# Query and key split in two fp32r parts, with score products and maxima products in opposite halves of the array

### What does this kernel compute?

```python
IMAGES, HEADS, DIM_HEAD = 16, 8, 16
dots = einsum('bhid,bhjd->bhij', q, k) * DIM_HEAD ** -0.5      # 1024 x 1024 for each head
attn1 = softmax(dots, axis=-1)
out1 = einsum('bhij,bhjd->bhid', attn1, v)
```

### What was edited?

q and k are split in two fp32r parts instead of three bf16 parts. Three pairs of parts are stacked on 48 rows, with two rows of shift 50. Heads 0 and 1 of a group of four lie on partitions 0 to 63, heads 2 and 3 on partitions 64 to 127. The units of the maxima are taken in an order that alternates between the two halves, and the program of TensorE issues a score product and a maxima product by turns: in each step the scores read one half of the array and the maxima the other. ScalarE writes the high part of q and k beside the full value; GpSimd makes only the low part. The rows of ones are copied by DMA instead of being set by GpSimd. The lines that declare tiles and semaphores, and those that only pass a new argument on, are left out here.

```diff
@@ -35,9 +35,14 @@
 PIECES = 4
 PIECE = TOK // PIECES
 EDGE = 64
-PAIRS = 6
+
+
+PARTS, PAIRS = 2, 3
+LANES = 2
+LANE = P // LANES
+LANE_HEADS = GROUP // LANES
 SHIFT_ROW = PAIRS * DH
-STACK = SHIFT_ROW + 3
+STACK = SHIFT_ROW + PARTS
 X_BUFS = 4
 
 FIRST = 2
@@ -100,6 +105,14 @@
 
 DCT_X = (0, 0, 1, -1, 0, 3, 0, 2)
 DCT_Y = (0, 1, 0, -1, 3, 0, 2, 0)
+
+
+def max_unit(n):
+
+    g, i = divmod(n, GROUP_ROWS)
+    lane = i % LANES
+    of_lane, t = divmod(i // LANES, TILES)
+    return g * GROUP + lane * LANE_HEADS + of_lane, t
 
 
 def side_order():
...
@@ -250,15 +263,23 @@
         table_i = sb("table_i", [P, 2, BLOCKS], I32)
         ends_i = sb("ends_i", [P, EXPERTS], I32)
 
-        q_parts = sb("q_parts", [P, 3, TOK], BF16)
-        k_parts = sb("k_parts", [P, 3, TOK], BF16)
+        q_parts = sb("q_parts", [P, PARTS, TOK], F32R)
+        k_parts = sb("k_parts", [P, PARTS, TOK], F32R)
 
 
         big = sb("big", [P, 4 * HEADS * TOK // 2], F32R)
         BIG_Q = HEADS * TOK // 2
 
         def stack(n):
-            return big[0:STACK, n * BIG_Q:(n + 1) * BIG_Q].bitcast(BF16).rearrange("p (h t) -> p h t", h=HEADS)
+            return big[:, n * BIG_Q:(n + 1) * BIG_Q].rearrange("p (h t) -> p h t", h=HEADS // LANES)
+
+        def lane_of(h):
+            return h % GROUP // LANE_HEADS
+
+        def lane_rows(stk, h, rows):
+
+            at = lane_of(h) * LANE
+            return stk[at:at + rows, h // GROUP * LANE_HEADS + h % LANE_HEADS, :]
 
         q_stack = (stack(0), stack(2))
         k_stack = (stack(1), stack(3))
...
@@ -433,11 +456,13 @@
                        (b2_t[:, :], "b2_t"), (token[:, :], "token"), (block_no[:, :], "block"),
                        (starts[:, :], "starts"), (b_gate[:, :].rearrange("p (t e) -> p t e", t=TILES), "b_gate")]
         FROM_SP = 8
-        LATE_INC = 16 * len(late_consts)
+
+        ones_rows = [k_stack[n][lane * LANE + SHIFT_ROW:lane * LANE + STACK, :, :] for n in range(2) for lane in range(LANES)]
+        LATE_INC = 16 * (len(late_consts) + len(ones_rows))
         CONST_INC = 16 * len(consts)
-        ROWS_INC = PAIRS * 16
-        STACK_INC = 2 * 16
-        SHIFT_INC = 3 * 16
+        ROWS_INC = 2 * PARTS * 16
+        STACK_INC = 2 * LANES * 16
+        SHIFT_INC = PARTS * LANES * 16
         SENT_INC = TILES * 16
         X_LATER = list(range(X_BUFS, IMAGES))
         X_LATER[STREAM:STREAM] = list(range(FIRST, X_BUFS))
@@ -469,32 +494,34 @@
                 if k:
                     for g in range(GROUPS):
                         sp.wait_ge(stack_in[(k - 1) % 2][g], ((k - 1) // 2 + 1) * STACK_INC)
-                sp.dma_start(q_rows[0:3].rearrange("s p t -> p s t"),
-                             q_parts[:, 0:1, :].broadcast_to([P, 3, TOK])).then_inc(rows_out, 16)
-                sp.dma_start(q_rows[3:5].rearrange("s p t -> p s t"),
-                             q_parts[:, 1:2, :].broadcast_to([P, 2, TOK])).then_inc(rows_out, 16)
-                sp.dma_start(q_rows[5], q_parts[:, 2, :]).then_inc(rows_out, 16)
+                sp.dma_start(q_rows[0:2].rearrange("s p t -> p s t"),
+                             q_parts[:, 0:1, :].bitcast(F32).broadcast_to([P, 2, TOK])).then_inc(rows_out, 16)
+                sp.dma_start(q_rows[2], q_parts[:, 1, :].bitcast(F32)).then_inc(rows_out, 16)
                 sp.wait_ge(qk_split, 2 * k + 2)
-                sp.dma_start(k_rows[0:3].rearrange("s p t -> p s t"), k_parts[:, 0:3, :]).then_inc(rows_out, 16)
-                sp.dma_start(k_rows[3:5].rearrange("s p t -> p s t"), k_parts[:, 0:2, :]).then_inc(rows_out, 16)
-                sp.dma_start(k_rows[5], k_parts[:, 0, :]).then_inc(rows_out, 16)
+                sp.dma_start(k_rows[0:2].rearrange("s p t -> p s t"), k_parts[:, :, :].bitcast(F32)).then_inc(rows_out, 16)
+                sp.dma_start(k_rows[2], k_parts[:, 0, :].bitcast(F32)).then_inc(rows_out, 16)
 
             def load_stacks(k, g):
                 sp.wait_ge(rows_out, (k + 1) * ROWS_INC)
                 if k >= 2:
                     sp.wait_ge(score_ready, 2 * (k - 2) * STEPS + (g + 1) * STEPS)
-                heads = slice(g * GROUP, (g + 1) * GROUP)
-                for stk, rows in ((q_stack, q_rows), (k_stack, k_rows)):
-                    by_row = rows.rearrange("s (d h) t -> (s d) h t", h=HEADS)
-                    sp.dma_start(stk[k % 2][0:SHIFT_ROW, heads, :],
-                                 by_row[:, heads, :]).then_inc(stack_in[k % 2][g], 16)
+                for lane in range(LANES):
+                    first_head = g * GROUP + lane * LANE_HEADS
+                    for stk, rows in ((q_stack, q_rows), (k_stack, k_rows)):
+                        by_row = rows.rearrange("s (d h) t -> (s d) h t", h=HEADS)
+                        sp.dma_start(stk[k % 2][lane * LANE:lane * LANE + SHIFT_ROW,
+                                                g * LANE_HEADS:(g + 1) * LANE_HEADS, :].bitcast(F32),
+                                     by_row[:, first_head:first_head + LANE_HEADS, :]).then_inc(stack_in[k % 2][g], 16)
 
             def load_shift(k, g):
                 sp.wait_ge(max_split, 2 * k + g + 1)
-                for j in range(3):
-                    sp.dma_start(q_stack[k % 2][SHIFT_ROW + j:SHIFT_ROW + j + 1, g * GROUP:(g + 1) * GROUP, :]
-                                 .rearrange("p h (t q) -> p (h t) q", q=P),
-                                 max_parts[:, j, :]).then_inc(shift_in, 16)
+                for lane in range(LANES):
+                    for j in range(PARTS):
+                        row = lane * LANE + SHIFT_ROW + j
+                        sp.dma_start(q_stack[k % 2][row:row + 1, g * LANE_HEADS:(g + 1) * LANE_HEADS, :]
+                                     .rearrange("p h (t q) -> p (h t) q", q=P).bitcast(F32),
+                                     max_parts[lane * LANE_HEADS * TILES:(lane + 1) * LANE_HEADS * TILES, j, :]
+                                     .bitcast(F32)).then_inc(shift_in, 16)
 
             rows_to_dram(0)
             load_stacks(0, 0)
...
@@ -635,12 +662,7 @@
             def split(k, n):
                 full, parts = ((q_f, q_parts), (k_f, k_parts))[n]
                 pool.wait_ge(side_free, side_at[("q", "k")[n], k, 1] + 1)
-                if k:
-                    pool.wait_ge(rows_out, k * ROWS_INC)
-                link(pool.tensor_copy(parts[:, 0, :], full))
-                link(pool.tensor_tensor(full, full, parts[:, 0, :], ALU.subtract))
-                link(pool.tensor_copy(parts[:, 1, :], full))
-                pool.tensor_tensor(parts[:, 2, :], full, parts[:, 1, :], ALU.subtract).then_inc(qk_split, 1)
+                pool.tensor_tensor(parts[:, 1, :], full, parts[:, 0, :].bitcast(F32), ALU.subtract).then_inc(qk_split, 1)
 
             def normalise2(k):
                 pool.wait_ge(bn2_done, k + 1)
@@ -814,17 +836,18 @@
                     pe.matmul(side, wvz[:, P:2 * P], norm_ch[k % 2][:, c * BANK:(c + 1) * BANK], start=True,
                               stop=True).then_inc(side_ready, 1)
 
-            def full_scores(k, n):
-                h, t = divmod(n, TILES)
-                if n % GROUP_ROWS == 0:
+            def full_scores(unit, c):
+                k, n = divmod(unit, STEPS)
+                h, t = max_unit(n)
+                if n % GROUP_ROWS == 0 and c == 0:
                     pe.wait_ge(stack_in[k % 2][h // GROUP], (k // 2 + 1) * STACK_INC)
-                unit = k * STEPS + n
                 if unit >= 2:
                     pe.wait_ge(max_done, unit - 1)
-                for c in range(HALVES):
-                    mm = pe.matmul(ps[:, M_BANK + 2 * (n % 2) + c, :], q_stack[k % 2][0:SHIFT_ROW, h, t * P:(t + 1) * P],
-                                   k_stack[k % 2][0:SHIFT_ROW, h, c * BANK:(c + 1) * BANK], start=True, stop=True)
-                mm.then_inc(full_ready, 1)
+                mm = pe.matmul(ps[:, M_BANK + 2 * (n % 2) + c, :],
+                               lane_rows(q_stack[k % 2], h, SHIFT_ROW)[:, t * P:(t + 1) * P],
+                               lane_rows(k_stack[k % 2], h, SHIFT_ROW)[:, c * BANK:(c + 1) * BANK], start=True, stop=True)
+                if c == HALVES - 1:
+                    mm.then_inc(full_ready, 1)
 
             def turn_maxima(k, g):
                 pe.wait_ge(max_done, k * STEPS + (g + 1) * GROUP_ROWS)
@@ -832,18 +855,18 @@
                 pe.matmul(ps[0:GROUP_ROWS, SIDE_BANK, 0:P], row_max[:, g * GROUP_ROWS:(g + 1) * GROUP_ROWS], ident[:, :],
                           start=True, stop=True).then_inc(side_ready, 1)
 
-            def scores(k, s):
+            def scores(k, s, i):
                 g, c, t, p = s // 32, s // 16 % 2, s // 2 % TILES, s % 2
-                if k < 2 and s == 0:
-                    pe.wait_ge(memset_done, k + 1)
-                if s % (STEPS // 2) == 0:
+                h = g * GROUP + LANE_HEADS * p + i
+                if s == 0 and i == 0:
+                    pe.wait_ge(late_in, LATE_INC)
```

(78 more changed lines are left out.)

### Where does the old version spend its time?

One profiled execution on the slowest core, in us unless ns is written; L12 is line 12 of the kernel. 1 busy time (PEld: TensorE's weight loads), 2 busy tenths in 40 slices (PEclk: granted clock), 3 DMA queues, 4 the chain that ended last, 5 costly groups with the idle time before them and its releaser, 6 DMA issues.

```text
span 2653.2 us, 33117 instructions
## 1 busy us (share of the span) xinstructions
PE 2226.7 (84%) x11552; PEld 908.3 (34%) x11552; DVE 1884.4 (71%) x2555; ACT 1456.6 (55%) x2833; POOL 1116.3 (42%) x1240
## 2 busy tenths in 40 slices
PE   2599999999999999999999999998986276767744
PEld 1223233332323232332323233332322255555533
DVE  7787888888778787888888787877841455655532
ACT  1167677666667676766667666766664033333320
POOL 4312335435162534435162534432233366655654
PEclk9999999999999999999999999999998588888875
DMA  5403214122221313122321313121111375555549
GB/s 196 133 11 96 88 27 135 33 97 65 88 82 48 105 31 98 33 97 65 88 75 55 104 31 99 34 88 41 44 58 51 122 228 193 168 169 167 163 142 343
DMA packets 109926, 264.83 MB, mean 100 GB/s; under 512 B 23048, under 2 KB 40912, under 8 KB 103184
## 3 DMA queue, kind: packets, MB, share of 16 engines
q1 hardware_dynamic: 87600, 217.77, 26.5%
q0 software_dynamic: 17280, 35.95, 3.9%
q10 hardware_dynamic: 4880, 8.99, 0.9%
HBM read 154.63 MB, written 111.56 MB: 100 GB/s over the span
## 4 chain that ended last, share of the span: by engine, by line
PE 55%; ACT 12%; POOL 8%; issue 8%; another core or an unknown queue 6%; DVE 5%; DMA 4%; SPq 2%; POOLq 0%; ACTq 0%; DVEq 0%
PE ps L857 16%; PE ps L845 16%; PE ps L825 11%; ACT region L1114 9%; DVE row_max L1359 2%; PE ps L802 2%; DMA region<-y_dram 2%; POOL norm_v L625 1%; ACT region L1194 1%; POOL region L629 1%; POOL region L628 1%; PE ps L889 1%; POOL y_dram L732 1%; PE ps L810 1%
## 5 line engine op out<-in xcount | busy, mean ns | idle before, releaser
L1359 DVE TENSOR_REDUCE row_max<-ps 128x1 f32<-128x1024 f32 x1024 | 1239.4, 1219 | 336.8 <-PE ps L825 270.0
L1114 ACT ACTIVATE region<-ps 128x512 f32<-128x512 f32 x2048 | 1113.7, 596 | 583.3 <-PE ps L845 513.8
L845 PE MATMUL ps<-big 99*128 99x512 bf16 x2048 | 672.4, 388 | 86.8 <-ACT region L1114 39.1
L825 PE MATMUL ps<-big 96*128 96x512 bf16 x2048 | 625.0, 387 | 28.6 <-DMA big<-k_rows 18.6
L857 PE MATMUL ps<-region 128*32 128x512 f32 x4096 | 559.4, 619 | 0.7 <-ACT region L1114 0.7
L845 PEld LDWEIGHTS ps<-big 99*128 99x128 bf16 x2048 | 160.9, 98 | 755.7 <-ACT region L1114 610.6
L732 POOL DMA_INDIRECT y_dram<-region x284 | 271.9, 957 | 201.5 <-ACT region L1194 121.3
L617 POOL TENSOR_TENSOR norm_v<-norm 128x8 f32<-128x8 f32 x32 | 6.7, 209 | 677.5 <-DVE norm L1350 677.4
L676 POOL DMA_INDIRECT xs_dram<-region,slot x256 | 256.2, 1001 | 81.3 <-issue 71.9
L825 PEld LDWEIGHTS ps<-big 96*128 96x128 bf16 x2048 | 200.8, 99 | 245.8 <-DVE row_max L1359 31.7
L978 PE MATMUL ps<-big 128*128 128x512 f32 x284 | 139.3, 491 | 103.0 <-ACT region L1186 33.1
(11 more groups left out here) (195 smaller groups left out, 2194.1 us busy)
## 6 DMA issues: line engine op xcount, KB each, us to landing
big<-w_dram SPq DMA_DIRECT2D x71, 514.0 KB
big<-q_rows SPq DMA_DIRECT2D x32, 768.0 KB, 5.7
big<-k_rows SPq DMA_DIRECT2D x32, 768.0 KB, 8.0
region<-xs_dram SPq DMA_DIRECT2D x71, 264.0 KB
region<-y_dram SPq DMA_DIRECT2D x16, 1024.0 KB, 10.5
region<-in_x SPq DMA_DIRECT2D x28, 512.0 KB, 7.1
q_rows<-q_parts SPq DMA_DIRECT2D x16, 768.0 KB
k_rows<-k_parts SPq DMA_DIRECT2D x16, 768.0 KB
```

Of the source, the lines that this page charges most:

```text
L825: mm = pe.matmul(ps[:, M_BANK + 2 * (n % 2) + c, :], q_stack[k % 2][0:SHIFT_ROW, h, t * P:(t + 1) * P], k_stack[k % 2][0:SHIFT_ROW, h, c * ...
L845: pe.matmul(ps[:, E_BANK + i, :], k_stack[k % 2][:, h, t * P:(t + 1) * P], q_stack[k % 2][:, h, c * BANK:(c + 1) * BANK], start=True, stop ...
L1114: act.activation(probs[:, u % 2, 2 * p + i, :], ps[:, E_BANK + i, :], ACT.Exp, scale=DH ** -0.5).then_inc(exp_done, 1)
L1359: dve.tensor_reduce(row_max[:, n:n + 1], ps[:, at:at + 2, :], AX.XY, ALU.max).then_inc(max_done, 1)
```

### What were the times without the change?

| what | before |
|---|---|
| median of 3 runs | 2653.25 us (2652.04 to 2658.89) |
| the profiled execution | 2655.06 us, span 2653.2 us |
| TensorE matmuls busy | 2226.7 us, 84% of the span |
| TensorE weight loads busy | 908.3 us, 34% |
| VectorE busy | 1884.4 us, 71% |
| ScalarE busy | 1456.6 us, 55% |
| GpSimd busy | 1116.3 us, 42% |
| maxima of VectorE (line 1359) | 1024 of 1219 ns |
| exponentials of ScalarE (line 1114) | 2048 of 596 ns |
| weight loads of the score products (line 845), bf16, 99 rows | 2048 of 98 ns |
| weight loads of the experts (line 978), fp32r, 128 rows | 284 of 217 ns |

### What did the forecast say?

TensorE was taken to set the pace in the images' stage; some 0.3 us less a pair over 512 pairs, about 155 us, gave a forecast of 2495 us, range 2390 to 2620.

### What happened to the run time?

The kernel now needs 2.9% more time.

The changed kernel takes 2736.01 us (median of 10 runs, 2718.39 to 2756.69) against 2661.58 us (10 runs, 2652.04 to 2665.62): 1.0289 times the time before, 95% interval 1.0257 to 1.0321. It is slower by 2.9%.

A forecast was written before the change was run, and what follows sets the result against it.

The forecast's parts named there:

- fp32r products take no longer than bf16 products: Images' stage: the two-part split costs no extra time for a product; fp32r products on 512 columns start 0.23 us apart.
- the two halves of the array work at once: Images' stage, TensorE: a maxima product hides behind a score product, removing up to four times 0.22 us a pair.
- The gain, put at 0.3 us a pair of steps: Images' stage: about 0.5 us of second-step maxima, against about 0.1 us slower weight loads in each of two links; 512 pairs.
- GpSimd is not on the path: GpSimd loses three of four split operations, ScalarE gains four copies of 0.6 us an image; neither is on the path.
- VectorE would stall TensorE more often: Images' stage: VectorE's side work stalls TensorE more often, as a late maximum also holds the second score product; no size given.
- The strongest way to the other side: Halves don't overlap, products wait for fp32r weights: 0.4 us a pair lost, less 0.2 saved, about 2750 us; slower 0.11.

### Why was the prediction wrong?

The prediction was 2495 us (2390 to 2620), faster; the kernel takes 2736 us instead of 2662, slower by 2.9%. The main cause is TensorE's clock, for which the prediction had no term. With products of 50 and 48 rows, half of the array, the clock stands at its low level (0.50) for far longer than with 99 and 96 rows. Fewer rows alone do that: the kernel before with its products cut to 51 and 48 rows, same type, order and length, took 3880 us instead of 2616, with the clock at 0.50 for 1894 us on end and TensorE busy for 1892 of them. In the changed kernel the low level lasts 297 us instead of 51 between the first scores and the last maxima, and the last 40 steps, which make no maxima, took 105.9 us instead of 67.4, at a clock of 0.54 instead of 0.95.

Point by point (a pair of steps is two steps with their eight score and maxima products and one group of value products):

- That fp32r products take no longer than bf16 products: right at the full clock. With score and maxima products in the same half of the array they started 0.23 us apart, and a pair of steps took 3.32 us while the clock was up, as in the kernel before. The weight loads went from 98 to 202 ns, as allowed for.
- That the two halves of the array work at once: right. Score and maxima products start within 0.01 us of each other. With both in the same half the kernel took 4196 us, nearly all of it at the low clock.
- The gain, put at 0.3 us a pair of steps, about 155 us: the mechanism is right, the size a little high. Two products at once took 0.33 us to the next two, where one after the other they took 0.44. Pairs at the full clock went from 3.62 to 3.38 us in the mean, 0.24 us, or 118 us over 490 pairs.
- The step that failed was to price everything at the full clock. The durations of the sum were those of products at the full clock, and nothing was set against a clock that could fall. Against pairs at the full clock, the pairs touched by the low level lost 188 us, 110 of them, instead of 47 us, 29 of them, so that the gain of 118 us turned into a loss of 23. Of these 141 us the low level itself is an estimated 80 (two steps take 4.59 instead of 3.09 us at it); the rest is longer pauses before the falls and side work in those pairs, not told apart further. Another 38.5 us came in the last 40 steps, where no product runs beside another and each score product fills half of the rows; 26.3 us of that came with fewer rows alone. The 7.0 us ahead of the first scores go with the low clock too: there the projections take 2.07 us instead of 1.02, and with fewer rows alone the first scores start at 138.4 us as well, instead of 131.4. With 1.7 us in the rest that is the 70.4 us between the two profiles.
- That GpSimd is not on the path: wrong. It has less to do (979 instead of 1116 us), but in each image TensorE reaches the transpose of GpSimd's layer norm 2.0 us earlier and GpSimd is done only 0.7 us earlier: TensorE stood for 2.04 us instead of 0.74, in all 50.2 us instead of 33.6, and most of these waits are followed by a fall of the clock. With two steps more for GpSimd the kernel took 2665 us instead of 2719, and the clock rose from 0.91 to 0.95. So about half of the loss hangs on these waits and the low clock behind them; part of them was there before the change, and the kernel before was not tried with the later transpose.
- That VectorE would stall TensorE more often: not at the maxima products, whose weight loads waited for it 32 times, 29.6 us in all, instead of 46 times and 31.7 us. New are 16 waits, 22.3 us in all, of the weight loads that turn the maxima; what these cost was not tried. In a stretch of 600 us VectorE was busy for 461 us instead of 486.
- The strongest way to the other side, no overlap and each product delayed by its weights, 2750 us: near the measured time by luck. The overlap came, and without it the products were not delayed at the full clock.

Not settled: what brings the clock back within the images, where two half-filled products run at once. One fp32 product of projections on 128 rows in each of the last steps lifted it from 0.54 to 0.87 there, and took the time itself; the same on 64 rows lifted it to 0.82; a bf16 product of constants, half as long, did not lift it for good. They differ in length, type and data.

### What carries over to other kernels?

A product that fills half of the array's rows takes the same time as a full one at the full clock, but TensorE may not stay at that clock: look at the granted clock of each stretch, and at the duration of one unchanged product (here the values, 1.06 or 1.93 us), before and after. Before halving the rows, count the stretches where no partner fills the other half, and the pauses after which the clock has to come back. A faster main engine arrives earlier at every other engine's hand-over, so check the slack of each of them, also of one that gets less work.

### What did the runs show of the hardware?

With products of 51 and 48 rows and 512 columns TensorE stayed at 0.50 of its clock for 1894 us, busy for 1892 of them; with 99 and 96 rows the clock was back 3.4 us after it had fallen behind a pause of 2 us. When both halves were filled at once it came back too, but after a like pause it took up to 17 us. After a run of 32 products of one column in the last image it stayed low for the 70 us that were left of the stretch. At the full clock products of the two halves started together, and the next two 0.33 us later; in one half they started 0.23 us apart. In one run the recorded clock said 1.00 over 1500 us in which products ran at the pace of 0.50.
